# Query and key parts by partition row in DRAM: one store per part and six loads per attention step

## The edit

The parts' buffer in DRAM changes its order of axes from (batch and head, projection, part, channel, column) to (batch, projection, head and channel, part, column), so that one partition's three parts lie side by side there. A projection's parts are stored by one DMA over 128 partitions instead of one for each head. A step's query stack is loaded as before in three DMAs (of 48, 32 and 16 rows), now from rows at a stride; its key stack in three DMAs as well, each of which repeats one part of the key three, two or one times, in place of six DMAs of 16 rows.

```diff
--- before.py
+++ after.py
@@ -46,6 +46,7 @@
 TERMS = PARTS * (PARTS + 1) // 2
 SK = TERMS * HD
 SHIFT0 = SK
+LOADS = 2 * PARTS
 STACK = SK + PARTS
 
 SLOTS = 4
@@ -302,7 +303,7 @@
             return ctx.enter_context(nc.semaphore(name))
 
 
-        parts_dram = nc.dram_tensor("parts_dram", (B * H, 4, PARTS, HD, N_ALL), BF16).ap()
+        parts_dram = nc.dram_tensor("parts_dram", (B, 4, H * HD, PARTS, N_ALL), BF16).ap()
 
         xs_dram = nc.dram_tensor("xs_dram", (NJ * P, C), F32).ap()
         ys_dram = nc.dram_tensor("ys_dram", (NJ * P, C), F32).ap()
@@ -679,23 +680,21 @@
                 sp.dma_start(dst, src).then_inc(s["w_loaded"], 16)
             first_part(SP, run, sp.Fori)
             for n in range(4):
-                sp.wait_ge(parts_stored[n], 16 * H * B)
+                sp.wait_ge(parts_stored[n], 16 * B)
             sp.wait_ge(s["wb_stored"], 48)
             sp.wait_ge(s["xs1_zeroed"], 32)
 
             def load_stacks(bh, m, slot, j):
 
                 need(sp, s["t_scored"], NT * (j - SLOTS + 1))
-                q, k = parts_dram[bh, 2 * m], parts_dram[bh, 2 * m + 1]
+                q, k = (parts_dram[bass.ds(bh // H, 1), 2 * m + i, bass.ds(bh % H * HD, HD), :, :].rearrange("o d a c -> (o d) a c")
+                        for i in range(2))
                 row = 0
                 for p in range(PARTS):
                     n = (PARTS - p) * HD
-
-                    sp.dma_start(q_st[slot][row:row + n, :],
-                                 q[0:PARTS - p].rearrange("a d c -> (a d) c")).then_inc(stack_loaded[slot], 16)
-                    for a in range(PARTS - p):
-                        sp.dma_start(k_st[slot][row + a * HD:row + (a + 1) * HD, :],
-                                     k[p]).then_inc(stack_loaded[slot], 16)
+                    sp.dma_start(q_st[slot][row:row + n, :], q[:, 0:PARTS - p, :].rearrange("d a c -> a d c")).then_inc(stack_loaded[slot], 16)
+                    sp.dma_start(k_st[slot][row:row + n, :], k[:, p:p + 1, :].rearrange("d a c -> a d c").to_broadcast((PARTS - p, HD, N_ALL))
+                                 ).then_inc(stack_loaded[slot], 16)
                     row += n
 
             def load_shift(slot, j):
@@ -936,7 +935,7 @@
             def row_scores(g, slot, t):
                 j = g * SLOTS + slot
                 if t == 0:
-                    pe.wait_ge(stack_loaded[slot], 16 * 9 * (g + 1))
+                    pe.wait_ge(stack_loaded[slot], 16 * LOADS * (g + 1))
                 n = NT * j + t
 
                 need(pe, s["row_exp"], n - 1)
@@ -1200,7 +1199,7 @@
                     n = int(item[2])
                     act.wait_ge(s["qk_ps"], 4 * b + n + 1)
 
-                    need(act, parts_stored[n], 16 * H * b)
+                    need(act, parts_stored[n], 16 * b)
 
                     scale = 2.0 * HD ** -0.5 if n % 2 == 0 else 1.0
                     nc.scalar.activation(as_pair(parts[:, n, 0, :]), pair(qk_pair(n, alone)), ACT.Copy, scale=scale)
@@ -1216,9 +1215,7 @@
 
                 need(act, s["qk_split"], 4 * b + n + 1)
                 settle(act, s["act_passed"])
-                for h in range(H):
-                    act.dma_start(parts_dram[b * H + h, n].rearrange("a d c -> d a c"),
-                                  parts[h * HD:(h + 1) * HD, n, :, :]).then_inc(parts_stored[n], 16)
+                act.dma_start(parts_dram[bass.ds(b, 1), n].rearrange("o p a c -> (o p) a c"), parts[:, n, :, :]).then_inc(parts_stored[n], 16)
 
             def run(i, items):
                 for kind, item in items:
@@ -1800,7 +1797,7 @@
             dve.wait_ge(s["v_sb"], B)
             for n in range(4):
 
-                dve.wait_ge(parts_stored[n], 16 * H * B)
+                dve.wait_ge(parts_stored[n], 16 * B)
             for i in range(SLOTS):
                 last = nc.vector.memset(k_st[i][SHIFT0:STACK, :], 1.0)
             last.then_inc(s["p1_done"], 1)
```

## The program it belongs to

```python
h = _L0_tok_ref(x, L0_tok_W, L0_tok_b)                  # conv, 750 -> 746 rows
h = h + _L0_attn_ref(_layernorm(h), ...)                # linear attention
h = h + _L0_ffn_ref(_layernorm(h), ...)                 # 6 experts, top-1 of top-2 gates
h = h + _L1_attn_ref(_layernorm(h), ...)
h = h + _L1_ffn_ref(_layernorm(h), ...)                 # 16 experts
# _L1_attn_ref:
q1, k1 = (heads(x @ Wq1), heads(x @ Wk1))
q2, k2 = (heads(x @ Wq2), heads(x @ Wk2))
attn1 = softmax(einsum('bhqd,bhkd->bhqk', q1, k1) * scale)
attn2 = softmax(einsum('bhqd,bhkd->bhqk', q2, k2) * scale)
...                                                     # window statistics of both give alpha
fused = alpha_full * attn1 + (1.0 - alpha_full) * attn2
out = einsum('bhqk,bhkd->bhqd', fused, v)
```

## The kernel as it stood

| | before |
|---|---|
| median of 3 runs (lowest to highest) | 2187.79 us (2181.93 to 2189.34) |
| profiled execution: time, span | 2178.13 us, 2176.3 us |
| busy share of the span: TensorE, VectorE, ScalarE, GpSimd | 78%, 80%, 73%, 46% |
| first part, second part, third part | 0 to about 543 us, to about 1840 us, to the end |
| granted TensorE clock, mean | 0.915 |
| stores of parts: number, KB each | 256, 72.0 |
| loads of stacks: number, KB each | 128 of 72.0, 128 of 48.0, 896 of 24.0 |
| TensorE's waits for ScalarE's copies of expert inputs, 180 to 500 us | 10.3 us in 12 waits |

### Profiler output for the unedited kernel

How to read it: one execution, slowest core, us unless ns; L and a number is a source line. 1 busy time by engine, 2 the same in 40 slices (tenths; PEclk the granted TensorE clock), 3 DMA queues, 4 the chain that set the end, 5 groups by cost and what they waited for, 6 DMA issues and landing times. The chain is left out here.

```text
span 2176.3 us, 45841 instructions
## 1 busy us (share of the span) xinstructions
PE 1704.6 (78%) x11000; PEld 897.8 (41%) x11000; DVE 1730.8 (80%) x3270; ACT 1591.7 (73%) x3081; POOL 1003.6 (46%) x1965
## 2 busy tenths in 40 slices
PE   5788888873687787887877877877877878788985
PEld 4677777762122222222222222222222222466663
DVE  5345565633899999999999999999999999465640
ACT  2244444432699999999999999999999999433321
POOL 1233333321135556556555555555555555363442
PEclk7799999986699999999999999999999999767865
DMA  3667777674111111111111111111111110135453
GB/s 88 190 174 198 198 197 197 189 202 93 34 29 31 31 28 32 30 28 33 29 29 32 29 30 32 28 31 31 28 32 30 28 32 24 31 116 150 129 147 106
DMA packets 241096, 170.05 MB, mean 78 GB/s; under 512 B 50016, under 2 KB 226248, under 8 KB 241032
## 3 DMA queue, kind: packets, MB, share of 16 engines
q1 hardware_dynamic: 217480, 138.17, 23.0%
q10 hardware_dynamic: 16384, 18.89, 3.7%
q0 software_dynamic: 7168, 12.24, 2.0%
HBM read 117.95 MB, written 51.19 MB: 78 GB/s over the span
## 5 line engine op out<-in xcount | busy, mean ns | idle before, releaser
L1814 DVE TENSOR_REDUCE stat<-ps 128x1 f32<-128x746 f32 x768 | 704.7, 918 | 6.9 <-PE ps L945 6.9
L958 PE MATMUL ps<-parts 99*128 99x373 bf16 (+1 forms) x1536 | 388.1, 334 | 141.6 <-ACT x_t L1258 61.9
L945 PE MATMUL ps<-parts 96*128 96x373 bf16 (+1 forms) x1536 | 390.4, 337 | 136.2 <-ACT rest L1249 59.2
L1258 ACT ACTIVATE x_t<-ps 128x746 f32<-128x746 f32 x384 | 308.2, 803 | 6.3 <-PE ps L958 5.6
L978 PE MATMUL ps<-x_t,v_head 128*17 128x373 f32 (+1 forms) x1536 | 312.4, 485 | 0.0
L945 PEld LDWEIGHTS ps<-parts 96*128 96x128 bf16 (+1 forms) x1536 | 107.5, 110 | 470.3 <-ACT xin L1249 120.3
L958 PEld LDWEIGHTS ps<-parts 99*128 99x128 bf16 (+1 forms) x1536 | 107.3, 109 | 383.6 <-ACT x_t L1258 164.5
L1536 POOL CAST mp<-stat 128x6 bf16<-128x6 f32 x128 | 24.2, 189 | 484.0 <-DVE stat L1814 484.0
L1249 ACT ACTIVATE xin<-ps,stat 128x746 f32<-128x746 f32 x192 | 171.4, 893 | 10.9 <-DVE stat L1814 10.0
L1563 POOL TENSOR_TENSOR stat<-stat,plus_half 128x6 f32<-128x6 f32 x128 | 170.9, 1335 | 14.8 <-POOL mp L1546 6.9
L1820 DVE TENSOR_REDUCE stat<-xin 128x1 f32<-128x746 f32 x192 | 175.3, 913 | 0.0
(11 more groups left out here) (284 smaller groups left out, 3395.7 us busy)
## 6 DMA issues: line engine op xcount, KB each, us to landing
arena<-in_L_ffn_w SPq DMA_DIRECT2D x176, 256.0 KB, 3.7
parts<-parts_dram SPq DMA_DIRECT2D x896, 24.0 KB, 1.7
parts_dram<-parts ACTq DMA_DIRECT2D x256, 72.0 KB, 2.1
ys_dram<-v_all SPq DMA_DIRECT2D x40, 256.0 KB, 2.2
parts<-parts_dram SPq DMA_DIRECT2D x128, 72.0 KB, 1.8
max_dram<-mp_t SPq DMA_DIRECT2D x512, 1.1 KB
v_all<-xs_dram SPq DMA_DIRECT2D x8, 832.0 KB, 6.3
parts<-parts_dram SPq DMA_DIRECT2D x128, 48.0 KB, 1.7
```

The lines of the kernel that those rows point to most:

```text
L945: last = nc.tensor.matmul(ps[0:m, 2 * (t % 2) + r, 0:W], q_st[slot][0:SK, c0:c0 + m], k_st[slot][0:SK, r * PITCH:r * PITCH + W], start=Tru ...
L958: last = nc.tensor.matmul(ps[0:m, 4 + r, 0:W], k_st[slot][0:STACK, c0:c0 + m], q_st[slot][0:STACK, r * PITCH:r * PITCH + W], start=True, s ...
L1258: nc.scalar.activation(e_ring[n_slot(slot, t)][:, :, 0:W], ps[:, 4:6, 0:W], ACT.Exp, scale=0.5).then_inc(s["t_exp"], 1)
L1814: nc.vector.tensor_reduce(stat[slot][:, 0, t:t + 1], ps[:, 2 * (t % 2):2 * (t % 2) + 2, 0:W], XY_AXES, ALU.max, negate=True).then_inc(s["n ...
```

## Timing with the edit

Change in run time: -0.49%.

| | before | after |
|---|---|---|
| median of 7 runs (lowest to highest) | 2186.64 us (2181.93 to 2189.34) | 2175.36 us (2171.38 to 2179.59) |
| ratio, 95% interval | | 0.9951, 0.9934 to 0.9967 |
| profiled execution: time, span | 2178.13 us, 2176.3 us | 2176.7 us, 2174.9 us |
| packets of ScalarE's queue, share of the 16 DMA engines | 16384, 3.7% | 4608, 2.2% |

What follows compares the result with a forecast made beforehand. VectorE bounds attention, TensorE the first part's body, a serial chain through ScalarE's queue its end. Terms 3.3 + 1 + 3.2 - 2 + 1.2 + 2 + 1.5, about 10 us of 2187.79, gave 2178 us, 2170 to 2187 in 8 of 10.

Steps and rivals of the forecast that it cites:

- The main cause: End of the first part: the gain lies in a serial chain through ScalarE's queue, held by bursts of store issues.
- The last batch's own chain: Serial chain where the first part ends, through ScalarE's queue: terms of 3.3, 1 and 3.2 us, less 2.
- the third product: End of the first part: its copy, held back until 529.16 by a burst, could start 3.3 us earlier with one issue.
- the fourth: End of the first part: later bursts press on the fourth product in the same way, perhaps 1 us more gain.
- the last burst: End of the first part: it takes 3.65 us before its last store lands; one issue saves 3.2 us.
- a longer landing: Last store of the first part: 576 KB in one transfer lands later, so 2 us are given back.
- The copies that end the expert layer: Expert layer of the last batch: its final copies wait behind such bursts too; 2 us of gain allowed.
- The body of the first part: TensorE sets the pace and has other matmuls during the eight issues; 1 to 2 us of gain allowed in all.
- The first stack: Start of the attention part: six loads in place of nine make the way to the first matmul 1.2 us shorter.
- Nothing from the loads in the attention part: Attention part: three loads fewer per step in SyncE's queue, which no engine waits for, gain nothing.
- strided loads come late: Attention part: later stack loads could cost 0.1 us in each of 128 steps, 13 us, time near 2191; slower 0.06.

## Looking back

### Why the prediction was right, and which of its steps missed

**The main cause was the one named.** The kernel became 11.3 us faster (ratio 0.9951, 0.9934 to 0.9967; 10 us had been forecast) because each set of parts is stored by one DMA instead of eight, and ScalarE's queue is free 3.3 us earlier each time. With eight stores put back and the six loads and the new order in DRAM kept, the kernel took 2184.15 us, as before (0.9996); with nine loads put back and one store kept, 2175.15 us, as after. With one store and seven DMAs of 64 bytes per partition behind it, it took 2190.59 us, though its transfers took 2.4% of the DMA engines as against 3.7% before and 2.2% after: it is the issues that cost, and not the time that the stores' data take. The new order serves the one short issue (0.34 us for all three parts, where an issue of one part into the old order took 0.62 us), but it isn't the gain by itself. With the old order and three stores the kernel took 2199.4 us, 13 us more than before, although ScalarE's queue was held for only 1.9 us each time; there the last store's data and TensorE's weights and rows came later. So fewer issues pay only where the transfers don't become slower by it.

**The last batch's own chain: right, and 1.7 us too small.** 5.5 us had been forecast for the way from its products to the first load of the attention part (3.3 for the third product, 1 for the fourth, 3.2 for the last burst, less 2 for a longer landing); 7.2 were measured from the last batch's transpose to that load (27.5 to 20.3 us). The landing was the part that was set too high: the 576 KB issued at 528.87 let SyncE's first load start at 531.95, 3.1 us, where a 72 KB store takes 2.1 us, so about 1 us was given back.

**The copies that end the expert layer: the right mechanism, mis-sized.** 2 us had been allowed for copies that wait behind bursts of stores at the end of the last expert layer, and 6.9 were measured from the copy of batch 6's gather positions to batch 7's transpose (72.5 to 65.6 us). The chain passes through three queues, and in this stretch it does so twice, near 447 us and again near 495 us. In the timeline of the kernel before, around 447 us, the last copy of the expert layer waits behind a burst, the rows of the next layer can only be loaded behind its store, and TensorE waits for them:

```profile
444.79 2.35 ACTq L1220 DMA_DIRECT2D parts_dram<-parts  x5
...
447.24 0.49 ACT L1120 ACTIVATE arena<-ps 128x384 f32<-128x384 f32 x1 [1.97 <-issue]
...
448.30 2.10 SPq L627 DMA_DIRECT2D arena<-xs_dram  x3
...
451.89 0.45 SPq L618 DMA_DIRECT2D arena<-in_L_ffn_w  x1
...
452.11 1.12 PE L870 MATMUL ps<-ident,arena 128*128 128x128 f32 x4 [5.16 <-DMA arena<-xs_dram]
...
494.67 0.49 ACT L1120 ACTIVATE arena<-ps 128x384 f32<-128x384 f32 x1 [1.97 <-issue]
```

After:

```profile
445.57 0.34 ACTq L1218 DMA_DIRECT2D parts_dram<-parts  x1
...
447.25 0.51 ACT L1119 ACTIVATE arena<-ps 128x384 f32<-128x384 f32 x1
...
448.86 1.46 SPq L628 DMA_DIRECT2D arena<-xs_dram  x3
...
451.59 0.91 SPq L619 DMA_DIRECT2D arena<-in_L_ffn_w  x1
...
451.66 0.66 PE L869 MATMUL ps<-ident,arena 128*128 128x128 f32 x4 [2.60 <-DMA arena<-xs_dram]
...
490.44 0.51 ACT L1119 ACTIVATE arena<-ps 128x384 f32<-128x384 f32 x1
```

Behind the burst of 444.79 the copy waited 1.97 us (at 447.24), now none; at 494.67 it waited 1.97 us again, and none at 490.44 after. TensorE waited 5.16 us for the rows, now 2.60; of that difference 2.1 us are only that it came later to the wait, at 449.06 and not at 446.95. With one store in the first seven batches and eight in the last the stretch stayed short, 65.4 us.

The 6.9 us are not all gain over the kernel before. The kernel after enters this stretch 2.7 us late, from the body below, and the first of the two copies starts at the same time in both, 447.24 and 447.25: the first missing burst only makes the delay good, and the way past the second brings the lead. Body and this stretch together became 4.2 us shorter, where 3.5 had been allowed for both; the transpose comes 4.1 us earlier.

**The body of the first part: wrong sign.** 1 to 2 us of gain had been allowed for the batches before the last ones; this body (from batch 0's normalisation to batch 6's gather positions, 402.4 us before) became 2.7 us longer. It was 2.0 to 2.2 us longer in the two other kernels with the same one store there, while with eight stores it was 402.4 us as before. TensorE's wait for expert weights from 41 to 443 us grew (total us, times, longest), before and after:

```profile
PE ps L881 <- DMA arena<-in_L_ffn_w: 2.3, 5, 0.7
```

```profile
PE ps L880 <- DMA arena<-in_L_ffn_w: 3.6, 5, 1.3
```

It was 3.0 to 4.0 us in the four kernels with one large store there and 2.0 to 2.3 us in the three with eight. A load of weights that is issued just behind a store takes SyncE's queue 0.91 us at 451.59 above, 0.45 at 451.89 before. The Trainium skill, "DMA: Bandwidth & Descriptors", section "Issuing engines are not separate DMA queues", says that DMAs of ScalarE's and SyncE's queues run on the same 16 DMA engines and interleave. By that a store can delay a load of weights, as these waits suggest; that one store of 576 KB does it more than eight of 72 KB is seen in the waits only, and its mechanism stays open. The longer wait makes 1.3 us of the 2.7. The rest of the growth isn't explained.

**The first stack: wrong sign.** A gain of 1.2 us had been forecast for the first stack of the attention part, from six loads in place of nine, as if loads were of equal cost; the way from the first load to the first matmul became 2.5 us longer (5.5 to 8.0 us). The six issues take 0.95, 0.74, 0.66, 0.63, 0.42 and 0.41 us against 0.36 to 0.45 each for the nine, so that six need the same 4.1 us as nine, and the matmul comes 3.9 us behind the last issue's end instead of 1.5. With nine loads and the new order it was 6.8 us, with nine and the old order 5.5. Busy time in stretches of 2 us (the last two figures are the share of the 16 DMA engines and GB/s), before and then after:

```profile
545.00:547.00 2.00, 0.00 (x0) 0.00 (x0) 1.38 (x2) 0.00 (x0) 0.00 (x0) 0.50 0.25 62
547.00:549.00 2.00, 0.21 (x1) 0.14 (x2) 0.00 (x0) 0.00 (x0) 0.00 (x0) 0.50 0.32 79
```

```profile
534.00:536.00 2.00, 0.00 (x0) 0.00 (x0) 1.06 (x2) 0.00 (x0) 0.00 (x0) 0.50 0.15 45
536.00:538.00 2.00, 0.00 (x0) 0.00 (x0) 0.00 (x0) 0.00 (x0) 0.00 (x0) 0.50 0.24 76
538.00:540.00 2.00, 0.07 (x1) 0.10 (x2) 0.00 (x0) 0.00 (x0) 0.00 (x0) 0.50 0.20 70
```

The engines are less busy just when the first stack is awaited, 0.15 to 0.24 against 0.25 to 0.32. The Trainium skill, "DMA: Bandwidth & Descriptors", section "Rules for kernel authors", states that an outermost dimension smaller than 16 (one of size 1 doesn't count) confines a DMA to at most that many engines; the new query and key loads have the number of parts outermost, 3, 2 and 1, and by our estimate from that rule 3 of 16 engines would be a share of 0.19. The shares lie around that value, in stretches that mix the three kinds of loads, but no row shows which engines a load used. So this cause is argued; loads in the order of channel and part, which would be the test, weren't tried.

**Nothing from the loads in the attention part: right.** It took 1300.9 us against 1302.1, with VectorE busy without a gap. SyncE's queue wasn't relieved either: in a step near 1000 us the six issues take 3.5 us, while nine at their medians of 0.37 and 0.33 us make about 3.1. The fear that strided loads come late in each of 128 steps didn't come true.

The sum up to the last row maximum, in the order body, copies, last batch's chain, first stack, attention part: +2.7 - 6.9 - 7.2 + 2.5 - 1.2 = -10.1 us. That it came near the 10 forecast is in part luck, as two terms had the wrong sign and two were set too low.

### What to carry to other kernels

Look for bursts of DMA issues in the queue of an engine that also computes, and ask which copies stand behind them; at about 0.4 us each, eight are worth a gain where the chain is serial and nothing where another engine has work. When DMAs are merged, price the loads on the other side of the buffer anew: the order in memory that makes the store one DMA gave loads that were fewer and together no quicker to issue and slower to arrive. And check a profile's clock by stretch before two spans are compared.

### What the runs showed of the hardware

- Issue time depends on the shape. At the start of the attention part the query loads took, with rows side by side in DRAM, 0.36 us the first time and 0.42 after it; at a stride with the part outermost, 0.95 us the first time and 0.76 after it for 48 rows, 0.66 for 32, 0.42 for 16. A store of 128 partitions with 4608 bytes each: 0.34 us; of 128 rows of 1536 bytes in the old order: 0.62 us.
- The granted clock can outweigh a gain of some us: with one store in the last batch only, four dips in the attention part, each to 0.93 over 50 us, went with 8.4 us in which VectorE was idle, more than the 7.5 us that the edit's own stretch had gained. In the other kernels' profiles the clock was 1.00 from 600 to 1800 us.
- In the third part the same program text took 324.5 to 344.7 us over the eight profiles; with the clock at 0.50 for 40 us in its middle the kernel after took 334.1 us.
